# Cross-attention: logit factor folded into the queries, negated maximum, value bias moved into the bias product

**Profiler page.** How to read it: one execution, slowest core, us unless ns; L and a number is a source line. 1 busy time by engine, 2 the same in 40 slices (tenths; PEclk the granted TensorE clock), 3 DMA queues, 4 the chain that set the end, 5 groups by cost and what they waited for, 6 DMA issues and landing times.

```text
span 1325.4 us, 21952 instructions
## 1 busy us (share of the span) xinstructions
PE 1176.5 (89%) x6672; PEld 939.5 (71%) x6672; DVE 1015.6 (77%) x2370; ACT 662.2 (50%) x1708; POOL 575.9 (43%) x544
## 2 busy tenths in 40 slices
PE   6947498899989934788999999999899999999899
PEld 3423156699974412356899999998699999999868
DVE  6479946698863499757788888888788888888862
ACT  4330033488853300044666666666566666666662
POOL 2455500366734465101554555555155555554600
PEclk9978698999999968799999999999999999999999
DMA  5640010200012920021100110111011101010000
GB/s 204 79 48 0 0 32 0 104 1 1 1 34 57 108 71 0 5 52 52 45 25 28 32 31 28 36 36 33 5 37 37 31 21 35 28 59 20 5 1 33
DMA packets 34874, 48.22 MB, mean 36 GB/s; under 512 B 3586, under 2 KB 27652, under 8 KB 34180
## 3 DMA queue, kind: packets, MB, share of 16 engines
q1 hardware_dynamic: 34820, 47.54, 15.4%
HBM read 36.00 MB, written 1.05 MB: 28 GB/s over the span
## 4 chain that ended last, share of the span: by engine, by line
DVE 29%; ACT 13%; issue 11%; PE 9%; DVEq 1%; ACTq 1%; SPq 0%; DMA 0%; POOL 0%
DVE NM L1593 7%; ACT PT3h L1164 5%; ACT P L1174 4%; DVE NS L1596 3%; DVE PT3l L1601 3%; DVE V L1579 3%; DVE C3l L1619 3%; DVE AR L1360 2%; PE bank L522 2%; PE bank L773 2%; PE bank L775 1%; PE bank L774 1%; DVE X L1586 1%; DVE HB L1299 1%; PE bank L635 1%
## 5 line engine op out<-in xcount | busy, mean ns | idle before, releaser
L1830 POOL TENSOR_TENSOR P<-P,RI 128x257 f32<-128x257 f32 x256 | 151.9, 616 | 273.1 <-DVE RI L1607 273.1
L1174 ACT ACTIVATE P<-bank,NS 128x257 f32<-128x257 f32 x256 | 119.5, 473 | 199.7 <-DVE NS L1596 187.6
L635 PE MATMUL bank<-AR,CONST 128*128 128x512 f32 x144 | 85.2, 754 | 75.5 <-DVE AR L1388 75.5
L1360 DVE TENSOR_TENSOR_SCAN AR<-AR,S 128x256 f32<-128x256 f32 x128 | 149.1, 1234 | 1.7 <-DVE AR L1388 0.5
L1601 DVE TENSOR_TENSOR PT3l<-bank,PT3h 128x512 fp32r<-128x512 f32 x128 | 88.6, 692 | 76.7 <-ACT PT3h L1164 74.6
L635 PEld LDWEIGHTS bank<-AR,CONST 128*128 128x128 f32 x144 | 34.3, 247 | 125.0 <-DVE AR L1388 83.4
L1773 POOL TENSOR_TENSOR AR<-AR 128x2048 f32<-128x2048 f32 x14 | 83.7, 5979 | 69.7 <-DVE AR L1360 58.9
L1792 POOL TENSOR_TENSOR P1R<-P1R,RI 128x512 f32<-128x512 f32 x64 | 85.7, 1339 | 52.1 <-DVE RI L1494 52.1
L511 PE MATMUL bank<-AR,WRK 128*128 128x512 f32 x208 | 98.3, 629 | 2.8 <-ACT AR L1006 2.8
L1593 DVE TENSOR_REDUCE NM<-bank 128x1 f32<-128x257 f32 x256 | 95.4, 413 | 0.2
L1823 POOL TENSOR_TENSOR V3l<-V,V3h 128x512 fp32r<-128x512 f32 x64 | 82.9, 1296 | 20.6 <-ACT V3h L1160 20.6
(11 more groups left out here) (211 smaller groups left out, 3806.2 us busy)
## 6 DMA issues: line engine op xcount, KB each, us to landing
AR<-AR SPq DMA_DIRECT2D x80, 128.0 KB, 6.1
WQK<-in_w SPq DMA_DIRECT2D x32, 256.0 KB, 2.6
KV<-in_w SPq DMA_DIRECT2D x2, 2048.0 KB, 8.3
WV<-in_wv SPq DMA_DIRECT2D x16, 256.0 KB, 2.6
WO<-in_w SPq DMA_DIRECT2D x32, 128.0 KB, 2.0
WRK<-in_wrk SPq DMA_DIRECT2D x1, 3200.0 KB, 11.9
WRK<-in_wrk SPq DMA_DIRECT2D x1, 2304.0 KB, 12.6
BV<-in_bv SPq DMA_DIRECT2D x16, 128.0 KB, 2.9
```

Of the source, the lines that this page charges most:

```text
L635: last = nc.tensor.matmul(banks[q][:, :], IDENT, src[:, 2 * q:2 * q + 2, :], start=(n == 0), stop=(n == 8), skip_group_check=True)
L1174: nc.scalar.activation(P3[:, s % 2, tt, 0:T + 1], banks[tt][:, 0:T + 1], ACT.Exp, scale=D3 ** -0.5, bias=NS3[:, s % 2, tt:tt + 1], accum_o ...
L1360: nc.vector.tensor_tensor_scan(SS[k % 2][:, d, 1:T + 1], WS[:, k, :], AK[k % 2][:, d, :], S0[:, S * k + d:S * k + d + 1], ALU.mult, ALU.ad ...
L1830: nc.gpsimd.tensor_tensor(P3[:, s % 2, tt, 0:T + 1], P3[:, s % 2, tt, 0:T + 1], RI3[:, s % 2, tt:tt + 1].to_broadcast([P, T + 1]), ALU.mul ...
```

**Timings so far.**

- median of three runs: 1323.88 us (1322.31 to 1324.48)
- span of the profiled execution: 1325.4 us
- TensorE busy: 1176.5 us, 89%
- VectorE busy: 1015.6 us, 77%
- ScalarE busy: 662.2 us, 50%
- GpSimd busy: 575.9 us, 43%
- stretch 600 to 900 us: TensorE, VectorE, ScalarE, GpSimd busy: 294.27, 249.03, 183.32, 141.10 us
- granted TensorE clock in that stretch: 1.00 of full

**Reference program.**

```python
qh = (q_in @ wq + bq).reshape(b, q_len, H, K)
kh = (kv_in @ wk + bk).reshape(b, t, H, K)
vh = (kv_in @ wv + bv).reshape(b, t, H, K)
kh = jnp.concatenate([kh, jnp.broadcast_to(bias_k, (b, 1, H, K))], axis=1)
vh = jnp.concatenate([vh, jnp.broadcast_to(bias_v, (b, 1, H, K))], axis=1)
scale = jnp.sqrt(jnp.asarray(K, q_in.dtype))
logits = jnp.einsum('bqhk,bthk->bhqt', qh, kh) / scale
weights = jax.nn.softmax(logits, axis=-1)
ctx = jnp.einsum('bhqt,bthk->bqhk', weights, vh).reshape(b, q_len, H * K)
return ctx @ wo + bo
```

**Patch.** The factor 128^-0.5 is multiplied once into the norm columns that make the queries' input and into the query biases; the exponential has no scale left. The maximum is written negated and is the exponential's bias itself, and each of the two exponentials waits for its own maximum. Values are made without a bias: ScalarE copies the high part straight from the bank and VectorE writes the remainder in the place of the addition. The value bias is loaded once by columns, subtracted from the extra value's column and put into a column of its own (17) of the bias product, which `PB` meets with a one. The pair's query and key biases are copied by ScalarE, two columns in place of three, and the remainders read theirs from `VECA`.

```diff
+            for a in range(2):
+                with nc.allow_non_contiguous_dma("value biases by columns"):
+                    sp.dma_start(BVC[:, a, :], bv_in[H3 // 2 * a:H3 // 2 * (a + 1), :].rearrange("i (k p) -> p (i k)", p=P)
+                                 ).then_inc(ld_bv, 16)
...
-                sp.wait_ge(v_added, 4 * I + 4)
-                load_bv(I + 1)
...
-                pe.wait_ge(ld_aux, 16 * (a + 1))
+                pe.wait_ge(bias_parted, 2 * a + 2)
...
+            def head_biases(H, par):
+
+                nc.scalar.copy(HB[:, par, :], VECA[:, BQ:BQ + 64].rearrange("p (w h) -> p w h", w=2)
+                               [:, :, bass.ds(H, 1)].squeeze(2)).then_inc(hb_ready, 1)
...
-                    act.wait_ge(v_added, 4 * I + n + 1)
-                    nc.scalar.copy(V3h[:, m:m + 2, :], V3[:, n % 2, :, :]).then_inc(v_hi, 1)
+                    act.wait_ge(v_full, 4 * I + n + 1)
+                    nc.scalar.copy(V3h[:, m:m + 2, :],
+                                   banks[bank][:, :].rearrange("p (m d) -> p m d", m=2)).then_inc(v_hi, 1)
...
-                act.wait_ge(s3_shift, G + 1)
...
                 for tt in range(2):
+                    act.wait_ge(s3_max, 2 * G + tt + 1)
                     nc.scalar.activation(P3[:, s % 2, tt, 0:T + 1], banks[tt][:, 0:T + 1], ACT.Exp,
-                                         scale=D3 ** -0.5, bias=NS3[:, s % 2, tt:tt + 1],
+                                         bias=NM3[:, s % 2, tt:tt + 1],
                                          accum_out=RS3[:, s % 2, tt:tt + 1]).then_inc(p3_ready, 1)
...
+            def scale_queries():
+
+                for v in (slice(LN3, LN3 + 8), slice(BQ, BQ + 32)):
+                    nc.vector.tensor_scalar(VECA[:, v], VECA[:, v], D3 ** -0.5, None, ALU.mult).then_inc(q_scaled, 1)
...
-                                                       HB[:, pr, 0:1],
+                                                       VECA[:, bass.ds(BQ + H, 1)],
...
-                    dve.wait_ge(v_full, 4 * I + n + 1)
-                    dve.wait_ge(ld_bv, 16 * (I + n // 4 + 1))
-                    if not (isinstance(I, int) and 4 * I + n < 2):
-                        dve.wait_ge(v_lo, 4 * I + n - 1)
-                    nc.vector.tensor_tensor(V3[:, n % 2, :, :],
+                    m = 2 * (n % 4)
+                    dve.wait_ge(v_hi, 4 * I + n + 1)
+                    nc.vector.tensor_tensor(V3l[:, m:m + 2, :],
                                             banks[bank][:, :].rearrange("p (m d) -> p m d", m=2),
-                                            BV[:, :].unsqueeze(1).to_broadcast([P, 2, 2 * D3]),
-                                            ALU.add).then_inc(v_added, 1)
+                                            V3h[:, m:m + 2, :].bitcast(F32), ALU.subtract).then_inc(v_lo, 1)
...
                     nc.vector.tensor_reduce(NM3[:, s % 2, tt:tt + 1], banks[tt][:, 0:T + 1], AX_X,
-                                            ALU.max).then_inc(s3_max, 1)
-                dve.wait_ge(s3_max, 2 * G + 2)
-                nc.vector.tensor_scalar(NS3[:, s % 2, :], NM3[:, s % 2, :], -D3 ** -0.5, None,
-                                        ALU.mult).then_inc(s3_shift, 1)
+                                            ALU.max, negate=True).then_inc(s3_max, 1)
...
-                nc.vector.memset(PB[:, :, 16:17], 1.0).then_inc(pb_one, 1)
+                nc.vector.memset(PB[:, :, H3:H3 + 2], 1.0).then_inc(pb_one, 1)
...
+            def part_biases(a):
+
+                pool.wait_ge(ld_bv, 32)
+                pool.wait_ge(ld_aux, 16 * (a + 1))
+                nc.gpsimd.tensor_tensor(BVOWN, BVOWN, BVC[:, a, :], ALU.subtract).then_inc(bias_parted, 1)
+                nc.gpsimd.tensor_scalar(BVD[:, :, H3], BVC[:, a, :], 1.0, None, ALU.mult).then_inc(bias_parted, 1)
...
-            def values_low(I, n):
-                m = 2 * (n % 4)
-                pool.wait_ge(v_hi, 4 * I + n + 1)
-                nc.gpsimd.tensor_tensor(V3l[:, m:m + 2, :], V3[:, n % 2, :, :],
-                                        V3h[:, m:m + 2, :].bitcast(F32), ALU.subtract).then_inc(v_lo, 1)
```

More of the change, by code:

```diff
@@ L68, in build_program @@
         S0 = sb("S0", [P, S * S])
+        BVC = sb("BVC", [P, 2, H3])
         CTh = sb("CTh", [P, C, NTOK], F32R)
@@ L122, in build_program @@
             WO3 = sb("WO3", [P, E], F32, scope)
-            BV = sb("BV", [P, 2 * D3], F32, scope)
-            HB = sb("HB", [P, 2, 3], F32, scope)
+            HB = sb("HB", [P, 2, 2], F32, scope)
             WOh = sb("WOh", [P, 2, E], F32R, scope)
             WOl = sb("WOl", [P, 2, E], F32R, scope)
-            V3 = sb("V3", [P, 2, 2, 2 * D3], F32, scope)
             V3l = sb("V3l", [P, TILES, 2 * D3], F32R, scope)
@@ L133, in build_program @@
             NM3 = sb("NM3", [P, 2, 2], F32, scope)
-            NS3 = sb("NS3", [P, 2, 2], F32, scope)
             RS3 = sb("RS3", [P, 2, 2], F32, scope)
@@ L145, in build_program @@
         BVD = AUX[:, 0:H3 * 32].rearrange("p (h k) -> p h k", h=H3)
+        BVOWN = AUX[:, 0:(H3 - 1) * 33 + 1:33]
         WAUX = [AUX[0:32, H3 * 32 + E * a:H3 * 32 + E * (a + 1)] for a in range(2)]
@@ L233, in build_program @@
         hb_ready = sem("hb_ready")
+        q_scaled, bias_parted = sem("q_scaled"), sem("bias_parted")
         h_rows, h_hi, h_lo, wqk_hi, wqk_lo, wo_hi, wo_lo, wv_hi, wv_lo, key_hi, key_lo = (
@@ L236, in build_program @@
                              "key_hi", "key_lo"))
-        qk_full, qk_hi, qk_lo, v_full, v_added, v_hi, v_lo, o_full, o_added = (
-            sem(n) for n in ("qk_full", "qk_hi", "qk_lo", "v_full", "v_added", "v_hi", "v_lo", "o_full",
+        qk_full, qk_hi, qk_lo, v_full, v_hi, v_lo, o_full, o_added = (
+            sem(n) for n in ("qk_full", "qk_hi", "qk_lo", "v_full", "v_hi", "v_lo", "o_full",
                              "o_added"))
-        s3_ready, s3_max, s3_shift, p3_ready, p3_inv, p3_scaled, p3_bias, p3_turned, pt3_hi, pt3_lo = (
-            sem(n) for n in ("s3_ready", "s3_max", "s3_shift", "p3_ready", "p3_inv", "p3_scaled", "p3_bias",
+        s3_ready, s3_max, p3_ready, p3_inv, p3_scaled, p3_bias, p3_turned, pt3_hi, pt3_lo = (
+            sem(n) for n in ("s3_ready", "s3_max", "p3_ready", "p3_inv", "p3_scaled", "p3_bias",
                              "p3_turned", "pt3_hi", "pt3_lo"))
@@ L370, in wait_taken @@
                 elif kind == "v":
-                    eng.wait_ge(v_added, 4 * I + n + 1)
+                    eng.wait_ge(v_lo, 4 * I + n + 1)
                 else:
@@ L435, in load_output_bias @@
                 sp.wait_ge(waux_out, a + 1)
-                sp.dma_start(WAUX[a][H3:H3 + 1, :], rows_in[a:a + 1, :]).then_inc(ld_bo, 16)
+                sp.dma_start(WAUX[a][H3 + 1:H3 + 2, :], rows_in[a:a + 1, :]).then_inc(ld_bo, 16)
             sp.wait_ge(x_sum, 12)
@@ L451, in load_wv @@
                              ).then_inc(ld_wv, 16)
-            def load_bv(I):
-                sp.dma_start(BV[:, :], bv_in[bass.ds(I, 1), :].to_broadcast([P, 2 * D3])).then_inc(ld_bv, 16)
             def pair_loads(I):
@@ L473, in _ @@
             load_wv(0)
-            load_bv(0)
             load_wo(0)
@@ L492, in _ @@
             load_wo(29)
-            sp.wait_ge(v_added, 60)
-            load_bv(15)
             sp.wait_ge(wo_lo, 30)
@@ L1135, in wo_high @@
                 nc.scalar.copy(WOh[:, par, :], WO3[:, :]).then_inc(wo_hi, 1)
+            def head_biases(H, par):
+                nc.scalar.copy(HB[:, par, :], VECA[:, BQ:BQ + 64].rearrange("p (w h) -> p w h", w=2)
+                               [:, :, bass.ds(H, 1)].squeeze(2)).then_inc(hb_ready, 1)
             def key_bias(H, par):
-                act.wait_ge(hb_ready, H + 1)
                 nc.scalar.copy(K3h[:, par, :, T:KEYS],
-                               HB[:, par, 2:3].unsqueeze(2).to_broadcast([P, B, 2])).then_inc(key_hi, 1)
+                               VECA[:, bass.ds(BIASK + H, 1)].unsqueeze(2).to_broadcast([P, B, 2])).then_inc(key_hi, 1)
             def take_high(I, kind, n, bank, before):
@@ L1198, in pair @@
                     if s == 0 and not final:
+                        act.wait_ge(qk_hi, 8 * I + 4)
                         qk_high(2 * I + 2, 0)
+                        head_biases(2 * I + 2, 0)
                     if s == 4 and not final:
+                        act.wait_ge(qk_hi, 8 * I + 8)
                         qk_high(2 * I + 3, 1)
+                        head_biases(2 * I + 3, 1)
                     if s % 4 == 1:
@@ L1237, in _ @@
                 if a == 0:
+                    act.wait_ge(q_scaled, 2)
+                    head_biases(0, 0)
+                    head_biases(1, 1)
                     key_bias(0, 0)
@@ L1296, in _ @@
         def _(dve):
-            def head_biases(H, par):
-                nc.vector.tensor_scalar(HB[:, par, :], VECA[:, BQ:HMASK].rearrange("p (w h) -> p w h", w=3)
```

(22 more changed lines are left out.)

**Predicted.** The prediction took TensorE to become the bound of the 16 cross-attention passes, each giving back 1.07 us of idle time: 17 us off 1324, so 1307 us, with a range of 1299 to 1315.

**After the run.** Faster: a run takes 1.6% less time than it did.

The changed kernel takes 1303.12 us (1302.26 to 1305.26, four runs) against 1324.18 us (1322.31 to 1324.95) of the kernel before: a ratio of 0.9842, 95% interval 0.9828 to 0.9856. The span of the profiled execution fell from 1325.4 to 1303.1 us, by 22.3.

The account below looks back on a forecast made before the run.

Parts of the forecast that it names:

- TensorE's own time: Matmul work per cross-attention pass: 8 x 3.96 + 4 x 1.42 = 37.4 us of 38.43, about 1.07 us idle.
- The cap on the gain: In the cross-attention passes TensorE can give back only 1.07 us each, so the gain is cut at 16 x 1.07 = 17 us.
- The shift as a sufficient cause: Operation between row maxima and exponentials, 0.36 us on average; deleting it saves at least 2.9 us per pass, above 1.07.
- The later start of the first exponential: In each attention step, the first exponential could start after the first maximum, a further 0.4 us earlier.
- The loop: VectorE and ScalarE chain in attention steps, from row maxima to next maxima, said to cause TensorE's 1.07 us idle per pass.
- What GpSimd is spared was not on the path: In the cross-attentions, work taken off GpSimd was claimed to lie off the critical path; no size given.
- The feared way to slower: In four value steps per pass, VectorE awaits ScalarE's value copy: 64 x 0.6 = 38 us, making 1345; slower given 0.05.

Follow-up runs that it names:

- The value path alone: Kernel before with value bias in the bias product, high part copied from the bank by ScalarE, remainder on VectorE, GpSimd free of it; shift kept: 1314.9 us, ratio 0.9921.
- the fold alone: Kernel before with logit factor folded, maximum written negated, each exponential awaiting its own maximum; value handling and head biases unchanged: 1309.4 us, ratio 0.9867.

**Why the prediction was right, and what it left out.**

The main cause, as measured: before the change a loop through VectorE and ScalarE kept a pass over two heads at 38.3 to 38.5 us, about 1 us above the 37.38 us of matmuls in it, and the change shortened the loop until TensorE alone sets the pass. After it the chain of the steady passes holds only matmuls, a pass takes 37.38 us, and leaving out two matmuls per step took another 1.85 us off a pass.

- **TensorE's own time was right.** The prediction added up 8 steps of 3.96 us and four projections of values of 1.42 us to 37.4 us, from starts of matmuls in a step that happened to run without a gap. Measured: 37.38. The cap on the gain came from there, and not from what the change saves on the other engines. The whole time, 1303.1 us, lay 4 us under the predicted 1307 and in the range.
- **The shift as a sufficient cause was right.** With only the logit factor folded and the maximum negated, the kernel took 1309.4 us for 1326.8 before it, and its passes 37.42 us. The later start of the first exponential, 0.4 us, which the prediction counted as a further gain, buys nothing once TensorE is the bound: given back, the ratio to the kernel before was 0.985 in place of 0.984.
- **The loop was named without its value steps.** The prediction's loop was row maxima, shift, exponentials, copy of the turned weights and its remainder. In the four steps of a pass with values it was longer: ScalarE waited for VectorE's addition of the bias and copied the values, and only then copied the turned weights, for which VectorE stood idle. One such step before (start us, us, idle before):

```profile
782.43 0.62 ACT L1160 CAST V3h<-V 128x512 fp32r<-128x512 f32 x1 [0.99 <-DVE V L1579]
782.95 0.58 ACT L1164 CAST PT3h<-bank 128x512 fp32r<-128x512 f32 x1
783.57 0.69 DVE L1601 TENSOR_TENSOR PT3l<-bank,PT3h 128x512 fp32r<-128x512 f32 x1 [1.10 <-ACT PT3h L1164]
```

  The change takes the addition out of this path as well, a saving that the prediction did not count. The value path alone, with the shift left in, gave 11.9 us and passes of 37.38 us, so it too suffices to bring the passes to TensorE's time. VectorE then stood 28.9 us in 300 for ScalarE's copies of the values and of the turned weights, where it had stood 36.6 for the latter alone; that this is what the value path gained by is read from these waits, and no run separates it.
- **"What GpSimd is spared was not on the path" agrees with the traces.** With an unread operation of the same size put back on GpSimd the passes were 38.32 us and the value path's gain was gone, which seems to refute it. But in the kernel before, no long shift ended with GpSimd's remainder of the values, and its removal left the shift at 0.368 us on average, from 0.362. The operation put back held up shifts that the old one had not, 0.521 us on average. That GpSimd can hold a small VectorE operation is plain all the same. The shift takes 0.169 us at its shortest and 1.192 at its longest. In the timeline before (start us, us) it ends with GpSimd's remainder of a weight:

```profile
766.93 1.28 POOL L1817 TENSOR_TENSOR WVl<-WV,WVh 128x512 fp32r<-128x512 f32 x1 [0.24 <-ACT WVh L939]
767.23 1.00 DVE L1596 TENSOR_SCALAR NS<-NM 128x2 f32<-128x2 f32 x1
```

  GpSimd was done at 768.21 and the shift at 768.23. The Trainium skill, "SBUF — State Buffer", section "SBUF: two separate sides", says that VectorE and GpSimd share a port pair as an exclusive lock: where a VectorE instruction runs in a mode that uses two ports, or has two inputs in SBUF, the one of the two engines that starts first holds the pair for its whole instruction and the other blocks. These rows agree: GpSimd's operation started first, and the shift ended 0.02 us after it.
- **The size of the gain was a little too small because the first and last passes were priced like the others.** The prediction took 16 passes at 1.07 us, 17 us. Twelve steady passes gave 12.2 us, near the 12.8 that it would have them give. The four first and last passes, the passage between the attentions with them, gave 3.6 + 1.8 + 2.5 = 7.9 us, about 2 each: there TensorE has fewer products (251 recorded matmuls in the first pass before, 275 in the second), and the loop stood further above it. The last pass is not TensorE's alone after the change either: of its 29.8 us, 28.1 hold a matmul. The remaining 2.4 us lie ahead of the first cross-attention. In the earlier attention over the context, which the change does not touch, the first scaled row maximum came at 252.4 us before and at 250.6 after, so 1.8 of them had appeared by then; that start lay between 248.4 and 252.4 us over the traced kernels, so they are not credited to the change.
- **The feared way to slower exists, but is covered.** VectorE does wait for ScalarE's copy of the values, which takes 0.584 us (0.6 was estimated): 15.9 us in 300 after the change. It is not on the chain, for the loop now has room for it.

The loop was so little above TensorE that several unlike edits each suffice: dropping the shift, taking the addition out of ScalarE's way with the value path, or only moving the copy of the values down ScalarE's order, which alone took the kernel before from 1325.2 to 1312.5 us and its passes to 37.43 us. The change contains two of them, and their gains, 17.4 and 11.9 us alone, overlap to 21. What the move of the head biases to ScalarE gives was not tried alone.

**What to carry to other kernels.**

When the chain runs through small operations beside a nearly full engine, add up that engine's own time from the starts of its instructions in a gapless step: the distance to the measured period caps every repair of the chain, and several repairs won't add up. Price the first and last passes by their own work. Look also at the order on each engine: an operation that waits in front of one on the chain can cost as much as a whole operation removed. And an operation put back tests the one taken out only where it runs beside the same instructions: compare in both traces what each of them delays.

**What the runs showed of the hardware.**

- A VectorE operation on 128x2 elements can stand still until a GpSimd operation ends, for about 1 us at most: the shift took 0.169 us at its shortest and 1.192 at its longest. Taken off the chain, the delay passes to the next small operation: after the change the copy of the extra key's weights has it. The timeline after:

```profile
763.95 1.29 POOL L1809 TENSOR_TENSOR WQKl<-WQK,WQKh 128x512 fp32r<-128x512 f32 x1
764.16 1.10 DVE L1615 TENSOR_SCALAR PB<-P 128x2 f32 x1
```

  It ends at 765.26, with GpSimd's operation at 765.24, and costs nothing there, since the exponential had started at 763.92.
- The granted clock of TensorE can fall to its lower level (1.2 GHz) for some microseconds in the passage between the two attentions. In the profiled execution with the fold alone it was 1.00 from 925 to 930 us with TensorE busy all 5.00 us, 0.88 in the next five and 0.50 from 935 to 940 us. Its last pass and passage took 60.30 us, where those of the whole change took 55.92 at a clock of 1.00. Single profiles differ by such microseconds; the mean pass does not.
